# Attention's sums of squares: one whole-width square on ScalarE and a reduction on VectorE, or eight squares per head on ScalarE with accumulated sums

## The chip, the cores and the metric

The program runs on one core of a Trainium2 chip. The time is device microseconds of one execution; the runs of the kernel before gave 928.78 (median of three, 924.97 to 929.61). The engines are TensorE (PE, its weight loads apart as PEld), VectorE (DVE), ScalarE (ACT), GpSimd (POOL) and SyncE (SP, which here only issues DMAs).

## The reference, cut to what matters

A decoder layer of three blocks (attention, a retention-like mixing, a mixture of experts) over 32 sequences of 64 tokens with 256 channels. The change is in the attention, in how queries and keys are normed. Each of the 16 heads of 128 channels is scaled by the reciprocal root of its own mean square, per token:

```
def rmsnorm(x, w):
    return x * jax.lax.rsqrt(jnp.mean(x * x, axis=-1, keepdims=True) + EPS) * w

q  = (hidden_states @ Wq + bq).reshape(B, S, NH, HD).transpose(0, 2, 1, 3)
q  = apply_rope(rmsnorm(q, qn_w), pos)
lk = (hidden_states @ Wlk + blk).reshape(B, S, NH, HD).transpose(0, 2, 1, 3)
lk = apply_rope(rmsnorm(lk, kn_w), pos)
ls = jnp.einsum('bhsd,bhtd->bhst', q, lk) * scale
```

So for each token and head a sum of 128 squares of the query and one of the key is needed before the pair is transposed and multiplied into scores.

## The kernel before, in words

The 2048 tokens are 16 tiles of 128. A tile has four steps (g = 0 to 3), one for each group of four heads, so there are 64 steps, s = 0 to 63. A step takes its four heads of queries and of keys (512 columns each) through a software pipeline: projected and biased in step s, rotated and scaled one step later, transposed, scored and softmaxed two later, multiplied with the values three later, and with the output weights four later. Every engine runs the stages of several steps in a fixed order, written by hand, and semaphores that count steps tie the engines together. Tiles 2 to 15 run in a loop; the first two and the last are written out.

In one step the engines do the following, in this order. Lines are those of the profile.

TensorE: transposes the rotated queries (L648) and keys (L651) of the step before last; output product (L661); transposes probabilities (L678); scores (L691, L694), which need both transposes copied to SBUF by ScalarE (`kT_copied`); projects the new queries (L630, 6 matmuls, `q_proj`); context product (L707); projects the new keys (`k_proj`) and values (`v_proj`) (L630, 12 matmuls).

ScalarE: copies of the transposes (L727 for queries, L729 for keys); copies of turned probabilities (L744); exponential (L756); context copy (L759); the square of all eight heads in one instruction of 1024 columns (L764); copy of the values (L766).

VectorE: in step 0 of a tile first the split of the next tile's tokens into high and low parts (L778, L780); the sums of squares over 128 columns, eight at once (L791, `summed_sq`); the second half of the rotation (L796, `rotated`); maxima and their subtraction (L812 to L816); query bias (L825, `q_biased`); sums of exponentials and the probabilities (L831 to L843); key bias (L848, `k_biased`); first half of the rotation (L853). In step 3 it also adds and norms the tile's output rows (L801 to L806, L861).

GpSimd: rotation products of queries and keys (L888, two instructions, after both biases); the sum of squares plus epsilon (L896, which waits for `summed_sq`, and counts `ms_ready`); its power -0.5 (L899); the scaling of queries and keys in place (L903, which also waits for `rotated`, and counts `normed`, on which TensorE's next transposes wait); copies of the compressed keys (L912).

The tile `qk_b` holds one step's biased queries and keys, `squares` the 1024 squares, and `ss` the eight sums, eight columns of a tile named stats. None of the three is doubled.

Of the kernel before, what the change touches and what calls it, by code (L numbers as in the profile page):

```python
# [18 lines left out]
ALU = mybir.AluOpType  # L19
ACT = mybir.ActivationFunctionType  # L20
AX_X = mybir.AxisListType.X
# [6 lines left out]
NH, HD = 16, 128  # L28
G = 4
# [39 lines left out]
def heads(ap, n):  # L69

    return ap.rearrange("p (h d) -> p h d", h=n)
# [17 lines left out]
def wait(eng, sem, value):  # L89

    if not (isinstance(value, int) and value <= 0):
        eng.wait_ge(sem, value)
# [398 lines left out]
def attention(nc, a, scratch, mem, banks):  # L491
# [5 lines left out]
    def carve(n):  # L497
        cursor[0] += n
        return mem["arena"][:, cursor[0] - n:cursor[0]]

    qk_b = carve(2 * GW)
    squares = carve(2 * GW)
# [23 lines left out]
    ss, inv = stats[:, 8:16], stats[:, 16:24]  # L526
# [6 lines left out]
    with ExitStack() as ctx:  # L533
        def sem(name):
            handle = ctx.enter_context(nc.semaphore(name))
            mem["used"].append(handle.num)
            return handle
# [1 line left out]

        q_proj, k_proj, v_proj = sem("q_proj"), sem("k_proj"), sem("v_proj")  # L540
        q_biased, k_biased, v_copied = sem("q_biased"), sem("k_biased"), sem("v_copied")
        squared, summed_sq, ms_ready, inv_ready = sem("squared"), sem("summed_sq"), sem("ms_ready"), sem("inv_ready")
        cos_part, sin_part, rotated, normed = sem("cos_part"), sem("sin_part"), sem("rotated"), sem("normed")
        q_turned, k_turned, qT_copied, kT_copied = sem("q_turned"), sem("k_turned"), sem("qT_copied"), sem("kT_copied")
        ck_placed, scored, maxed, s_shifted = sem("ck_placed"), sem("scored"), sem("maxed"), sem("s_shifted")
# [13 lines left out]
        def has(s0, g, lag):  # L559

            return not isinstance(s0, int) or 0 <= s0 + g - lag < STEPS

        def tiles(eng, tile):


            tile(0, 0)
            tile(1, ST)
            with eng.Fori(2, TILES) as t:
                tile(t, t * ST)
            tile(TILES, STEPS)  # L570

        @block.sync
        def _(sp):
            xT = a["xT"].rearrange("(k p) (t n) -> t p k n", p=P, n=P)
            xr = a["x"].rearrange("(t p) d -> t p d", p=P)
            cwr = scratch.rearrange("(t r) n -> t r n", r=P)

            def at(view, t):
                return view[t] if isinstance(t, int) else view[bass.ds(t, 1)][0]

            def tokens(t):

                wait(sp, x_split, t - 1)
                sp.dma_start(x_t, at(xT, t)).then_inc(x_loaded, 16)

            def rest(t):

                wait(sp, h_summed, t)
                sp.dma_start(x_res, at(xr, t)).then_inc(res_loaded, 16)

                wait(sp, o_ready, t)
                sp.dma_start(cw_t, at(cwr, t)).then_inc(cw_loaded, 16)

            rows_of = mem["routed_rows"].rearrange("(t p r) d -> t p r d", p=P, r=8)
            nothing = mem["wds_raw"][:, :, :].rearrange("p i d -> p (i d)")[:, 0:XD].unsqueeze(1).to_broadcast([P, 8, XD])

            def clear(t):

                sp.dma_start(at(rows_of, t), nothing).then_inc(mem["cleared"], 16)

            store_cw(sp, scratch, mem, 1)
            tokens(1)

            sp.wait_ge(mem["cw_stored"], 16 * 2 * NC)
            rest(0)
            clear(0)
            with sp.Fori(1, TILES - 1) as t:
                tokens(t + 1)
                rest(t)
                clear(t)  # L610
            for t in range(TILES - 1, ROWS // (8 * P)):
                clear(t)
            rest(TILES - 1)

            sp.dma_start(first_ctx(mem), a["ctxT"].rearrange("(h p) n -> p h n", p=P)[:, :, 0:P]).then_inc(mem["ctx_loaded"], 16)

            sp.wait_ge(q_biased, STEPS)
            sp.wait_ge(k_biased, STEPS)
            for k in range(KD):
                load_raw(sp, a, mem, "gateT", k)  # L620
# [97 lines left out]
        @block.scalar  # L718
        def _(act):
            def tile(t, s0):  # L720
                for g in range(ST):
                    s = s0 + g
                    if has(s0, g, 2):

                        wait(act, q_turned, s - 1)
                        wait(act, scored, s - 2)
                        nc.scalar.activation(qT, bank_t0[:, :], ACT.Copy).then_inc(qT_copied, 1)  # L727
                        wait(act, k_turned, s - 1)
                        nc.scalar.activation(kT[(g + 2) % ST][:, :, :, 0:S],  # L729
                                             bank_t1[:, :].rearrange("p (h b k) -> p h b k", h=G, b=2),  # L730
                                             ACT.Copy).then_inc(kT_copied, 1)
                    if has(s0, g, 3):

                        wait(act, p_turned, s - 2)
                        if g == 2:

                            wait(act, pc_turned, t)
                        wait(act, ctx_ready, s - 3)
                        if isinstance(t, int) and t == 0 and g == 3:
                            act.wait_ge(zeroed, 5)  # L740
                        src = bank_p[:, 0:256].rearrange("p (a q) -> p a q", a=2)
                        for hj in range(2):
                            for b in range(2):
                                last = nc.scalar.activation(pT[b * S:(b + 1) * S, hj::2, b * S:(b + 1) * S],  # L744
                                                            src[hj * S:(hj + 1) * S, :, b * S:(b + 1) * S], ACT.Copy)
                        last.then_inc(pT_copied, 1)
                        if g == 2:
                            wait(act, o_ready, t - 1)
                            for b in range(2):
                                nc.scalar.activation(pcT[b * PC:(b + 1) * PC, b * S:(b + 1) * S],  # L750
                                                     bank_p[0:PC, 256 + b * S:256 + (b + 1) * S], ACT.Copy)
                            nc.scalar.activation(sinkT[SINK0:SINK0 + NH, :], bank_p[PC:PC + NH, 256:256 + P],
                                                 ACT.Copy).then_inc(pcT_copied, 1)
                    if has(s0, g, 2):
                        wait(act, s_shifted, s - 1)
                        nc.scalar.activation(e_sb, shifted, ACT.Exp, scale=SCALE).then_inc(exped, 1)  # L756
                    if has(s0, g, 3):
                        wait(act, ctx_ready, s - 2)
                        nc.scalar.activation(ctxT, bank_t0[:, :], ACT.Copy, scale=0.5).then_inc(ctx_copied, 1)  # L759
                    if has(s0, g, 0):  # L760
                        wait(act, q_biased, s + 1)
                        wait(act, k_biased, s + 1)
                        wait(act, summed_sq, s)
                        nc.scalar.activation(squares, qk_b, ACT.Square).then_inc(squared, 1)  # L764
                        wait(act, v_proj, s + 1)
                        nc.scalar.activation(v_sb[g], bank_v[:, :], ACT.Copy).then_inc(v_copied, 1)  # L766
            tiles(act, tile)

        @block.vector
        def _(dve):  # L770
# [11 lines left out]
            def tile(t, s0):  # L782
                for g in range(ST):
                    s = s0 + g
                    if g == 0 and has(s0, 0, 0) and not (isinstance(t, int) and t == 0):
                        split(t)
                    if has(s0, g, 1):

                        wait(dve, squared, s)
                        wait(dve, ms_ready, s - 1)  # L790
                        nc.vector.tensor_reduce(ss, heads(squares, 2 * G), AX_X, ALU.add).then_inc(summed_sq, 1)  # L791
                        r = rot[(g + 1) % 2]
                        wait(dve, cos_part, s)
                        wait(dve, sin_part, s)
                        rr = heads(r, 2 * G)[:, :, 0:ROT]
                        nc.vector.tensor_tensor(rr, rr, heads(rot_part, 2 * G), ALU.add).then_inc(rotated, 1)  # L796
# [21 lines left out]
                    if has(s0, g, 0):  # L818

                        if isinstance(t, int) and t == 0 and g < 2:  # L820
                            dve.wait_ge(bias_loaded[g], 32 if g == 0 else 32 * (ST - 1))
                        wait(dve, squared, s)
                        wait(dve, sin_part, s)
                        wait(dve, q_proj, s + 1)
                        nc.vector.tensor_tensor(qk_b[:, 0:GW], bank_q[:, :], mem["qk_bias"][:, 0, g * GW:(g + 1) * GW],  # L825
                                                ALU.add).then_inc(q_biased, 1)
# [1354 lines left out]
```

## Time and profile before

| | us |
|---|---|
| median of three runs | 928.78 |
| the profiled execution | 928.95 |
| its span | 927.0 |
| TensorE busy | 852.9 (92%) |
| VectorE busy | 686.5 (74%) |
| GpSimd busy | 598.9 (65%) |
| ScalarE busy | 459.3 (50%) |

The attention takes the stretch from about 52 us to about 651 us; prologue before it, mixing and feed-forward behind it. A row of the timeline gives the start in us from the span's start, the time it took, engine and line, what it writes and reads, the count, and in brackets how long the engine stood idle before it and what ended that. A stretch where an engine's row has no bracket is one where it went from one instruction to the next.

### The profile page before, as it was taken

The page shows a single profiled execution, that of the slowest core. Times are in us where ns is not written, and L with a number is a line of the kernel's source. Part 1 is how long each engine was busy: PE and PEld are TensorE (multiplying, and loading weights), DVE is VectorE, ACT ScalarE, POOL GpSimd, SP SyncE. Part 2 cuts the span into 40 slices and gives each one's busy share as a digit, 9 for nine tenths or more (in the row PEclk, how much of TensorE's full clock was granted, in tenths as well). Part 3 has the DMA queues.
Part 4 walks back from the last instruction along what each step waited for, and adds up shares of the span by engine and source line. Part 5 has one row for each costly group of instructions (what it writes and reads, how often), then busy time and mean ns, then how long its engine had stood idle before and what let it go on. Part 6 is the DMA issues. An engine that isn't in the chain of part 4 may idle for free. (4 is left out here: it accounts for less than half of the span.)

```text
span 927.0 us, 18156 instructions
## 1 busy us (share of the span) xinstructions
PE 852.9 (92%) x5811; PEld 714.1 (77%) x5818; DVE 686.5 (74%) x1582; ACT 459.3 (50%) x1007; POOL 598.9 (65%) x777
## 2 busy tenths in 40 slices
PE   2989999999999999999999999997899888899980
PEld 1767888888888888888888888886776667799970
DVE  5769788798888887887988888874475667555546
ACT  0625554555545554545555455454344655366643
POOL 3068787877877878878778788783071377244432
PEclk9999999999999999999999999999999998999996
DMA  9850202012022021020220220602620012244453
GB/s 318 284 168 8 57 7 64 15 47 63 0 63 57 6 63 46 17 63 2 61 63 0 63 57 6 148 17 79 166 91 1 24 52 75 81 117 126 121 176 136
DMA packets 56942, 69.63 MB, mean 75 GB/s; under 512 B 5686, under 2 KB 51430, under 8 KB 56006
## 3 DMA queue, kind: packets, MB, share of 16 engines
q1 hardware_dynamic: 50054, 58.23, 22.4%
q0 software_dynamic: 3472, 9.35, 2.7%
q10 hardware_dynamic: 3376, 1.54, 0.6%
q8 instruction: 22, 0.36, 0.2%
q14 instruction: 18, 0.15, 0.1%
HBM read 37.61 MB, written 31.50 MB: 75 GB/s over the span
## 5 line engine op out<-in xcount | busy, mean ns | idle before, releaser
L630 PE MATMUL psum<-w_split,x_parts 128*128 128x512 f32 x1152 | 297.3, 403 | 2.4 <-PEq L197 2.4
L630 PEld LDWEIGHTS psum<-w_split,x_parts 128*128 128x128 f32 x1152 | 209.5, 190 | 40.9 <-issue 2.5
L888 POOL TENSOR_TENSOR arena<-arena,rot_s 128x256 f32<-128x256 f32 x128 | 157.7, 1252 | 68.8 <-issue 35.8
L764 ACT ACTIVATE arena<-arena 128x1024 f32<-128x1024 f32 x64 | 68.0, 1063 | 126.4 <-DVE arena L848 126.4
L899 POOL TENSOR_TENSOR stats<-stats 128x8 f32<-128x8 f32 x64 | 123.1, 1924 | 5.0
L903 POOL TENSOR_TENSOR arena<-arena,stats 128x1024 f32<-128x1024 f32 x64 | 122.2, 1910 | 5.0
L661 PE MATMUL psum<-wo,arena 128*128 128x256 f32 x512 | 122.3, 382 | 1.4 <-ACT arena L759 1.4
L744 ACT ACTIVATE arena<-psum 64x128 f32<-64x128 f32 x256 | 69.2, 270 | 69.6 <-PE psum L678 67.2
L661 PEld LDWEIGHTS psum<-wo,arena 128*128 128x128 f32 x512 | 93.1, 192 | 12.0 <-ACT arena L759 1.8
L853 DVE TENSOR_TENSOR arena<-arena,rot_c 128x1024 f32<-128x1024 f32 x64 | 78.4, 1226 | 8.4
L791 DVE TENSOR_REDUCE stats<-arena 128x8 f32<-128x1024 f32 x64 | 77.6, 1213 | 0.0
L2105 POOL DMA_INDIRECT y_rows<-arena x39 | 37.4, 959 | 58.3 <-ACT arena L1741 58.0
L707 PEld LDWEIGHTS psum<-arena 128*128 128x128 f32 x512 | 66.9, 191 | 7.8 <-ACT arena L744 2.6
L707 PE MATMUL psum<-arena 128*128 128x128 f32 x512 | 67.9, 275 | 2.0 <-ACT arena L744 2.0
L759 ACT ACTIVATE arena<-psum 128x512 f32<-128x512 f32 x64 | 38.2, 598 | 38.6 <-PE psum L707 38.5
L825 DVE TENSOR_TENSOR arena<-psum,qk_bias 128x512 f32<-128x512 f32 x64 | 44.1, 689 | 17.6 <-PE psum L630 17.6
L837 DVE TENSOR_TENSOR arena<-arena,stats 128x256 f32<-128x256 f32 x64 | 54.3, 848 | 2.2
L756 ACT ACTIVATE arena<-arena 128x276 f32<-128x276 f32 x64 | 27.7, 433 | 54.8 <-DVE arena L816 54.3
L796 DVE TENSOR_TENSOR arena<-arena 128x512 f32<-128x512 f32 x64 | 44.1, 690 | 14.4 <-POOL arena L888 14.4
L691 PE MATMUL psum<-arena 128*64 128x69 f32 x1024 | 45.0, 229 | 7.6 <-ACT arena L729 7.6
L848 DVE TENSOR_TENSOR arena<-psum,qk_bias 128x512 f32<-128x512 f32 x64 | 44.0, 688 | 10.7 <-PE psum L630 10.7
L691 PEld LDWEIGHTS psum<-arena 128*64 128x64 f32 x1024 | 36.2, 136 | 19.5 <-issue 18.5
(271 smaller groups left out, 1685.2 us busy)
## 6 DMA issues: line engine op xcount, KB each, us to landing
routed_rows<-wds_raw SPq DMA_DIRECT2D x17, 1032.0 KB, 7.3
arena<-routed_rows SPq DMA_DIRECT2D x39, 129.0 KB
arena<-y_rows SPq DMA_DIRECT2D x8, 512.0 KB, 4.6
x<-in_x SPq DMA_DIRECT2D x1, 2048.0 KB, 9.1
wo<-in_Wo SPq DMA_DIRECT2D x1, 2048.0 KB, 16.1
arena<-in_Wq SPq DMA_DIRECT2D x1, 2048.0 KB, 20.7
arena<-in_Wlk SPq DMA_DIRECT2D x1, 2048.0 KB, 17.3
arena<-in_Wlv SPq DMA_DIRECT2D x1, 2048.0 KB, 7.5
```

The lines of the kernel that those rows point to most:

```text
L630: last = nc.tensor.matmul(bank[:, :], xs[:, k, :], w_split[:, i, part, k, g * GW:(g + 1) * GW], start=n == 0, stop=n == 5)
L661: nc.tensor.matmul(bank_o[:, 0:D], ctxT[:, j * P:(j + 1) * P], wo[:, g * G + j, :], start=g == 0 and j == 0, stop=False)
L691: nc.tensor.matmul(bank_s[b * S:(b + 1) * S, j * NK:(j + 1) * NK], qT[:, j * P + b * S:j * P + (b + 1) * S], kT[(g + 2) % ST][:, j, b, :], ...
L707: last = nc.tensor.matmul(bank_t0[:, j * P:(j + 1) * P], v_sb[(g + 1) % ST][:, j * HD:(j + 1) * HD], pT[:, j, :], start=True, stop=True)
L744: last = nc.scalar.activation(pT[b * S:(b + 1) * S, hj::2, b * S:(b + 1) * S], src[hj * S:(hj + 1) * S, :, b * S:(b + 1) * S], ACT.Copy)
L764: nc.scalar.activation(squares, qk_b, ACT.Square).then_inc(squared, 1)
L791: nc.vector.tensor_reduce(ss, heads(squares, 2 * G), AX_X, ALU.add).then_inc(summed_sq, 1)
L837: nc.vector.tensor_tensor(heads(p_loc, G), e_sb[:, :, 0:S], over(rsums[:, 0:G], S), ALU.mult)
L853: nc.vector.tensor_tensor(rot[g % 2].rearrange("p (i h d) -> p i h d", i=2, h=G), qk_b.rearrange("p (i h d) -> p i h d", i=2, h=G), mem["r ...
L888: last = nc.gpsimd.tensor_tensor(halves(part[:, i]), halves(src[:, i, :, 0:ROT])[:, :, ::-1, :], mem["rot_s"][:, i, :].rearrange("p (a b) ...
L899: nc.gpsimd.tensor_tensor(inv, ms, neg_half, ALU.pow).then_inc(inv_ready, 1)
L903: nc.gpsimd.tensor_tensor(r, r, over(inv, HD), ALU.mult).then_inc(normed, 1)
```

## The change

ScalarE no longer squares the 1024 columns in one instruction. It squares each head by itself, 128 columns, and lets the instruction also write the sum over its columns into that head's column of `ss`. The four heads of queries go as soon as `q_biased` is there, the four of keys wait for `k_biased`. The eighth counts `summed_sq`. The reduction on VectorE is gone, and so is the semaphore `squared`. ScalarE takes over VectorE's wait on `ms_ready` (the sums of the step before must have been read before they are overwritten), and VectorE's wait ahead of the query bias is now for `summed_sq` instead of `squared`. Lines behind the new loop are moved by four, on VectorE below the reduction by one.

```
-                        wait(act, k_biased, s + 1)
-                        wait(act, summed_sq, s)
-                        nc.scalar.activation(squares, qk_b, ACT.Square).then_inc(squared, 1)
+                        wait(act, ms_ready, s)
+                        for h in range(2 * G):
+                            if h == G:
+                                wait(act, k_biased, s + 1)
+                            last = nc.scalar.activation(squares[:, h * HD:(h + 1) * HD], qk_b[:, h * HD:(h + 1) * HD], ACT.Square,
+                                                        accum_out=ss[:, h:h + 1])
+                        last.then_inc(summed_sq, 1)
                         wait(act, v_proj, s + 1)
...
-                        wait(dve, squared, s)
-                        wait(dve, ms_ready, s - 1)
-                        nc.vector.tensor_reduce(ss, heads(squares, 2 * G), AX_X, ALU.add).then_inc(summed_sq, 1)
                         r = rot[(g + 1) % 2]
...
-                        wait(dve, squared, s)
+                        wait(dve, summed_sq, s)
                         wait(dve, sin_part, s)
                         wait(dve, q_proj, s + 1)
```

ScalarE's queue in the loop, before: context copy, square, value copy, then the copies of the next step's transposes.

```order
 L759 ACTIVATE arena<-psum 128x512 [waits ctx_ready]
 L92 REGISTER_ALU
 L764 ACTIVATE arena<-arena 128x1024 [waits summed_sq,k_biased,q_biased]
 L766 ACTIVATE arena<-psum 128x512 [waits v_proj]
 L727 ACTIVATE arena<-psum 128x512 [waits scored,q_turned]
 L729 ACTIVATE arena<-psum 128x8x64 [waits k_turned]
```

And now, the same place:

```order
 L759 ACTIVATE arena<-psum 128x512 [waits ctx_ready]
 L92 REGISTER_ALU
 L766 ACTIVATE arena,stats<-arena 128x128 [waits ms_ready,q_biased]
 L766 ACTIVATE arena,stats<-arena 128x128 x3
 L766 ACTIVATE arena,stats<-arena 128x128 [waits k_biased]
 L766 ACTIVATE arena,stats<-arena 128x128 x3
 L770 ACTIVATE arena<-psum 128x512 [waits v_proj]
 L727 ACTIVATE arena<-psum 128x512 [waits scored,q_turned]
 L729 ACTIVATE arena<-psum 128x8x64 [waits k_turned]
```

One instruction has become eight, four of them ahead of the wait for the keys; what stands behind them is the same.

VectorE's queue from the end of a tile's written-out step 2 to the start of step 3's maxima, where nothing but the reduction has gone. Before:

```order
 L848 TENSOR_TENSOR arena<-psum,qk_bias 128x512 [waits k_proj]
 L853 TENSOR_TENSOR arena<-arena,rot_c 128x1024 [waits k_biased,q_biased,k_turned]
 L791 TENSOR_REDUCE stats<-arena 128x8 [waits ms_ready,squared]
 L796 TENSOR_TENSOR arena<-arena 128x8x64 [waits sin_part,cos_part]
 L812 TENSOR_REDUCE stats<-psum 128x4 [waits exped,scored]
```

And now:

```order
 L849 TENSOR_TENSOR arena<-psum,qk_bias 128x512 [waits k_proj]
 L854 TENSOR_TENSOR arena<-arena,rot_c 128x1024 [waits k_biased,q_biased,k_turned]
 L797 TENSOR_TENSOR arena<-arena 128x8x64 [waits sin_part,cos_part]
 L813 TENSOR_REDUCE stats<-psum 128x4 [waits exped,scored]
 L814 TENSOR_REDUCE stats<-psum 128x4
```

The reduction and its two waits have left the queue, and the second half of the rotation follows the first.

## Rows read from the trace of the kernel before

**Rows 1.** Windows: busy us (instructions) of PE, PEld, DVE, ACT, POOL; clock, DMA

```profile
300.00:400.00 100.00, 98.92 (x685) 83.15 (x684) 85.27 (x182) 52.84 (x120) 81.07 (x104) 1.00 0.12 30
...
600.00:640.00 40.00, 37.48 (x264) 31.20 (x262) 28.36 (x64) 20.94 (x48) 29.55 (x38) 0.96 0.18 61
```

**Rows 2.** Waits of PE: line, what it waited for, us in total, times, longest

```profile
PE psum L691 <- ACT arena L729: 7.6, 16, 1.9
...
PE psum L648 <- POOL arena L903: 2.3, 2, 1.8
```

**Rows 3.** Timeline of PE, attention's last full tile and its drain

```profile
593.76 0.70 PE L691 MATMUL psum<-arena 128*64 128x69 f32 x16
...
602.16 0.38 PE L678 MATMUL psum<-ident,arena 128*128 128x128 f32 x2
602.90 0.70 PE L691 MATMUL psum<-arena 128*64 128x69 f32 x16 [0.36 <-ACT arena L729]
...
611.71 0.70 PE L691 MATMUL psum<-arena 128*64 128x69 f32 x16
...
634.59 0.96 PE L648 MATMUL psum<-ident,arena 128*128 128x128 f32 x4 [1.81 <-POOL arena L903]
```

**Rows 4.** Timeline of ACT, steps 3, 0 and 1 around the same tile

```profile
588.30 0.60 ACT L759 ACTIVATE arena<-psum 128x512 f32<-128x512 f32 x1 [0.76 <-PE psum L707]
...
592.38 0.60 ACT L729 ACTIVATE arena<-psum 128x512 f32<-128x512 f32 x1
...
597.01 0.60 ACT L759 ACTIVATE arena<-psum 128x512 f32<-128x512 f32 x1 [0.18 <-PE psum L707]
600.28 1.06 ACT L764 ACTIVATE arena<-arena 128x1024 f32<-128x1024 f32 x1 [2.68 <-DVE arena L848]
601.25 0.58 ACT L766 ACTIVATE arena<-psum 128x512 f32<-128x512 f32 x1
...
602.20 0.60 ACT L729 ACTIVATE arena<-psum 128x512 f32<-128x512 f32 x1
...
610.22 0.60 ACT L729 ACTIVATE arena<-psum 128x512 f32<-128x512 f32 x1
```

**Rows 5.** Timeline of DVE, step 0 of the tile and two rows of step 2

```profile
593.59 1.21 DVE L791 TENSOR_REDUCE stats<-arena 128x8 f32<-128x1024 f32 x1
...
597.64 1.80 DVE L837 TENSOR_TENSOR arena<-arena,stats 128x256 f32<-128x256 f32 x1
...
599.52 0.68 DVE L848 TENSOR_TENSOR arena<-psum,qk_bias 128x512 f32<-128x512 f32 x1
...
615.44 0.47 DVE L837 TENSOR_TENSOR arena<-arena,stats 128x256 f32<-128x256 f32 x1
...
616.34 0.69 DVE L848 TENSOR_TENSOR arena<-psum,qk_bias 128x512 f32<-128x512 f32 x1 [0.28 <-PE psum L630]
```

**Rows 6.** Timeline of POOL, step 0 of the tile and of the drain

```profile
590.63 2.44 POOL L888 TENSOR_TENSOR arena<-arena,rot_s 128x256 f32<-128x256 f32 x2 [1.97 <-DVE arena L848]
594.95 0.51 POOL L896 TENSOR_TENSOR stats<-stats 128x8 f32<-128x8 f32 x1 [1.88 <-DVE stats L791]
...
597.26 1.90 POOL L903 TENSOR_TENSOR arena<-arena,stats 128x1024 f32<-128x1024 f32 x1
...
630.32 0.51 POOL L896 TENSOR_TENSOR stats<-stats 128x8 f32<-128x8 f32 x1 [0.69 <-DVE stats L791]
```

**Rows 7.** Lines and forms: line, engine, shapes, count, busy us, mean ns

```profile
L756 ACT ACTIVATE arena<-arena 128x276 f32<-128x276 f32 x64 | 27.7, 433 | 54.8 <-DVE arena L816 54.3
...
L272 ACT ACTIVATE arena<-arena 128x16 f32<-128x16 f32 x1 | 0.2, 218 | 5.3 <-DVE arena L354 5.3
```

**Rows 8.** Instructions of one line on DVE, with an accumulated sum: ns

```profile
L393 DVE DVE_READ_ACCUMULATOR2_ANT arena<- x1: 82/82/82, 40.7 to 40.7; 128x1 f32 x1
```

**Rows 9.** Timeline of PE, the first steps of the attention

```profile
65.11 0.70 PE L691 MATMUL psum<-arena 128*64 128x69 f32 x16 [0.74 <-ACT arena L729]
...
73.11 0.70 PE L691 MATMUL psum<-arena 128*64 128x69 f32 x16 [1.88 <-ACT arena L729]
```

More of the change, by code:

```diff
@@ L541, in attention @@
         q_biased, k_biased, v_copied = sem("q_biased"), sem("k_biased"), sem("v_copied")
-        squared, summed_sq, ms_ready, inv_ready = sem("squared"), sem("summed_sq"), sem("ms_ready"), sem("inv_ready")
+        summed_sq, ms_ready, inv_ready = sem("summed_sq"), sem("ms_ready"), sem("inv_ready")
         cos_part, sin_part, rotated, normed = sem("cos_part"), sem("sin_part"), sem("rotated"), sem("normed")
```

## The prediction

> **What bounds the kernel now.** I read the windows first. In a stretch of 100 us in the middle of the attention TensorE is busy for 98.92, VectorE for 85.27, GpSimd for 81.07 and ScalarE for 52.84 [rows 1]. TensorE sets the pace there, so the 1.21 us of VectorE that each step loses [rows 5] are worth nothing by themselves. What is to be had is TensorE's idle time, and the list of its waits says where that is: 7.6 us in 16 waits of the scores L691 for ScalarE's copy of the turned keys, L729, and 2.3 us in two waits of the transposes L648 for GpSimd's scaling, L903 [rows 2].
>
> The timelines place them. Of the 16 waits two belong to the filling of the pipeline, 0.74 and 1.88 us [rows 9]. The other 14 come once a tile, in step 1, and are 0.36 us each, as at 602.90 [rows 3]; 14 x 0.36 = 5.0, and with 0.74 and 1.88 this is the 7.6. In the other three steps of a tile the scores start without a wait.
>
> Why step 1? The copy that they wait for ends at 602.20 + 0.60 = 602.80, and L691 starts 0.10 later [rows 3, 4]. It is the end of a row on ScalarE without a gap: square at 600.28, value copy at 601.25, key copy at 602.20 [rows 4]. The square waited 2.68 us for step 0's key bias, L848, which VectorE ran at 599.52 with no idle time before it [rows 4, 5]; in step 2 the same L848 waits for TensorE instead [rows 5]. So in step 0, and only there, VectorE is late, by its own queue: it splits the next tile's tokens, then sums squares at 593.59, and its product L837 takes 1.80 us there against 0.47 in step 2 [rows 5]. During those 1.80 us, 597.64 to 599.44, GpSimd runs L903, 597.26 to 599.16 [rows 5, 6]; L837 ends just behind it. And L903 is late because L896 stood idle 1.88 us for VectorE's sum [rows 6].
>
> **The change part by part: VectorE and GpSimd in step 0.** The reduction goes, so L796 takes its place at 593.59 and is done before 594.8. GpSimd's rotation products end at 590.63 + 2.44 = 593.07; the sums will be there (ScalarE has them in the step before), so L896 starts at once, L903 2.31 us behind it (597.26 - 594.95) at about 595.4, and ends at 597.3 [rows 6]. That is ahead of L837, which starts at 597.64 at the latest. It should then take about 0.47 us, and the key bias is free of VectorE's queue at 598.2. Now the keys' projection is late next: in step 2 L848 runs, waiting for it, 616.34 - 611.71 = 4.63 us after the scores began; the order is the same in step 0, which gives 593.76 + 4.63 = 598.39 [rows 3, 5]. The key bias thus moves from 599.52 to 598.39, 1.13 us earlier. In steps 1 to 3 VectorE loses its 1.21 us to waits for TensorE and GpSimd, and nothing moves.
>
> **ScalarE: eight squares for one.** Call c the time from one square with its sum to the next. The trace shows no such pair on ScalarE. From 433 ns for 276 columns and 218 for 16, 128 columns take 218 + 112 x 215/260 = 311 ns [rows 7]. Neighbours overlap by about 0.1: after the square of 1.06 us the next starts 0.97 later [rows 4]. That leaves 0.21 for a square. Reading the sum out is a small instruction of its own on VectorE, of 82 ns [rows 8]; on ScalarE it lies between nothing and the 218 ns of the smallest instruction in rows 7. So c is between 0.21 (the read hidden) and 0.53 (both in full, no overlap); with the 82 ns it is 0.29 with overlap and 0.39 without. I take 0.34, nearest to the pair on VectorE, the only one shown.
>
> From the key bias to the value copy there were 0.97 us; there will be 4c = 1.36, so key copies come 0.39 later than they would. What room is there? Step 3: the key copy ends at 592.98, could be followed by L691 at 593.08, and L691 runs at 593.76 without a wait, so 0.68 [rows 3, 4]. Step 1's: 610.92 against 611.71, so 0.79 [rows 3, 4]. Step 2's is larger, as TensorE adds two short products there. From 4c - 0.97 = 0.68 follows c = 0.41. The other limit is ScalarE's own queue, where eight squares follow the context copy of 588.30: 588.80 + 8c must not pass 591.43 (the value copy's old start, 0.95 ahead of 592.38 as 601.25 is of 602.20) by more than 0.68, which is again c = 0.41 [rows 4]. In step 0, key squares start at 598.39 + 0.76 = 599.15; the key copy then ends 4c + 1.55 later, and with 0.10 more must be there when TensorE is free at 602.16 + 0.38 = 602.54 [rows 3, 4]: c below 0.43. At c = 0.34 all four steps have room, and the 0.36 us wait is gone with 0.3 to spare.
>
> A rule of the Trainium skill speaks against this part: by the section on the TRN2 errata in VectorE: DVE Perf Modes, ScalarE and VectorE instructions that read SBUF pay a fixed cost each, so tiles should hold 512 elements or more. Its figure of 224 + 128 cycles at 1.2 GHz would make a square 293 ns, near the 311 above; if the read paid the fixed cost as well, c would be an estimated 0.48. The overlap that rows 4 show says less; no row here decides it for pairs.
>
> **The waits that move.** ScalarE's new wait on `ms_ready` comes behind the context copy of 597.01, and L896 was done by 595.5 even when it was late [rows 4, 6]; behind that wait are queued the value copy and the key copy, but it costs nothing as long as it is met. VectorE's wait ahead of the query bias is met one step early, as before. DMA issues are untouched.
>
> **Sum**, against the profiled execution's 928.95 (its span is 927.0, and the median of the runs, 928.78, is next to it): 14 waits of 0.36, -5.0. Filling: the 1.88 us wait [rows 9] hangs on the same square and grows by 0.39 (-0.1 to 1.15 over the range of c); the 0.74 us wait hangs on the transposes and stays. Drain: TensorE's 1.81 us wait for L903 [rows 3] shrinks by the 0.69 that L896 waited for the reduction, less some 0.1 for the new hand-over [rows 6], -0.6. Together -5.2: 923.7, or 0.56% less.
>
> **Rivals.** A: the pair costs more, ScalarE becomes the bound (slower). By the queue of rows 4 the waits behind the late squares, at c = 0.48, are 0.53 for step 3's (588.80 + 3.84 against 591.43 + 0.68), 0.42 for step 1's, which have 0.11 more room, and 0.46 for step 0's (597.51 + 3.84 against 602.54 - 1.65); less the 0.36 that was there, 1.05 a tile, or 15.8 over 15 tiles: 945. At 0.53 it is 2.25 a tile, 963. At c = 0.435 the waits add up to the old 0.36 and the time stays; it decides from there, and is past 0.5% from 0.45. For it: eight small instructions with reads have never shown their price here. Against it: the overlap in rows 4 and the 82 ns in rows 8. The errata section of the Trainium skill's VectorE: DVE Perf Modes, read as above, would end in this rival.
>
> B: the wait in step 1 stays (no change). If L903 does not come ahead of L837, or its 1.80 us has another cause, the key bias gains little, and the 0.39 of the squares is added or cancels: between 0 and +0.4 a tile, 929 to 934, likeliest 930. For it: VectorE's 1.80 is put down to GpSimd by nothing but the overlap of two rows. Against it: the two ends lie 0.28 us apart, and L837 is short wherever L903 runs elsewhere [rows 5, 6].
>
> C: all goes as said, but the clock gives or takes some. Over the drain's 40 us the granted clock was 0.96 [rows 1]: 1.6 us of full rate lost to a stretch at 1.2 instead of 2.4 GHz, in the stretch of the 1.81 us wait. A shorter wait may keep it at 2.4 GHz, 922; a shift of all that follows may bring such a stretch elsewhere, 925.5.
>
> **How the numbers follow.** Forecast with C's two ends 70% (922 to 925.5), A 14%, B 10%, c between 0.41 and 0.45 6% (925 to 933). The predicted time is the forecast's 923.7. The range takes in C's gain and some noise below, 920.5, and B and the in-between case above, 934; A beyond it and a little below are left out. About 0.5% (4.6 us) is what a measurement of this kernel can tell from no change, and the forecast lies just past it, so its 70% are split: faster 0.44, and within 0.5% 0.26 of it, to which B and the in-between case add 0.16 to make 0.42; slower 0.14 is A.
>
> **What would show it.** In the changed trace: no wait of L691 for the key copy in the loop, 8.78 us from step 0's scores to step 1's instead of 602.90 - 593.76 = 9.14 [rows 3]; the product now at L838 near 0.47 in step 0; L896 behind L888 without idle time; the squares 0.29 to 0.39 apart; the drain's wait near 1.2. It is wrong if the squares are 0.42 or more apart, if L691 waits in step 3 or 1, or if TensorE finds another wait that the list does not show now.

## The result, and the profile after

| | median us | runs |
|---|---|---|
| before | 928.80 (922.58 to 933.05) | 14 |
| after | 921.96 (916.79 to 926.43) | 14 |

The ratio is 0.9931, with a 95% interval of 0.9913 to 0.9948: faster by 0.69%, where 923.7 and 0.56% were forecast. The profiled execution of the changed kernel took 926.43, the slowest of its 14, for a reason that the clock shows (below); its span is 924.3.

The list of TensorE's waits, in answer to [rows 2] (line, what it waited for, us in total, times, longest):

```profile
PE psum L691 <- ACT arena L729: 2.8, 2, 2.0
...
PE psum L648 <- POOL arena L904: 1.8, 2, 1.2
```

Of the 16 waits of the scores two are left, those of the filling (the first steps, in which the pipeline is not yet full). The 14 in the loop have gone. The timeline of TensorE from the same step 0 to the same step 2 as in [rows 3]:

```profile
589.48 0.38 PE L678 MATMUL psum<-ident,arena 128*128 128x128 f32 x2
589.79 0.70 PE L691 MATMUL psum<-arena 128*64 128x69 f32 x16
...
598.51 0.70 PE L691 MATMUL psum<-arena 128*64 128x69 f32 x16
...
607.30 0.70 PE L691 MATMUL psum<-arena 128*64 128x69 f32 x16
...
629.56 0.66 PE L648 MATMUL psum<-ident,arena 128*128 128x128 f32 x4 [1.19 <-POOL arena L904]
```

From step 0's scores to step 1's there are now 8.72 us instead of 9.14, and the wait in the drain (the steps behind the last tile, which empty the pipeline) is 1.19 instead of 1.81.

VectorE in that step 0, in answer to [rows 5]:

```profile
589.61 0.69 DVE L797 TENSOR_TENSOR arena<-arena 128x512 f32<-128x512 f32 x1
...
593.52 0.45 DVE L838 TENSOR_TENSOR arena<-arena,stats 128x256 f32<-128x256 f32 x1
...
594.43 0.69 DVE L849 TENSOR_TENSOR arena<-psum,qk_bias 128x512 f32<-128x512 f32 x1 [0.30 <-PE psum L630]
```

GpSimd there, in answer to [rows 6]:

```profile
586.66 2.43 POOL L889 TENSOR_TENSOR arena<-arena,rot_s 128x256 f32<-128x256 f32 x2 [1.95 <-DVE arena L849]
589.05 0.24 POOL L897 TENSOR_TENSOR stats<-stats 128x8 f32<-128x8 f32 x1
...
591.28 1.90 POOL L904 TENSOR_TENSOR arena<-arena,stats 128x1024 f32<-128x1024 f32 x1
```

L897 follows the rotation products without idle time; the scaling L904 ends at 593.18, ahead of the product L838, which takes 0.45 us instead of 1.80; the key bias L849 now waits for TensorE, 594.43 - 589.79 = 4.64 us after the scores began.

ScalarE's four squares of keys and the value copy behind them, in answer to [rows 4], from its timeline:

```profile
595.15 0.31 ACT L766 ACTIVATE arena<-arena 128x128 f32<-128x128 f32 x1 [0.35 <-DVE arena L849]
595.37 0.19 ACT L766 ACTIVATION_READ_ACCUMULATOR arena<-arena 128x1 f32 x1
595.47 0.29 ACT L766 ACTIVATE arena<-arena 128x128 f32<-128x128 f32 x1
...
596.25 0.18 ACT L766 ACTIVATION_READ_ACCUMULATOR arena<-arena 128x1 f32 x1
596.34 0.57 ACT L770 ACTIVATE arena<-psum 128x512 f32<-128x512 f32 x1
```

From the first square to the value copy there are 1.19 us (0.97 before), and the queries' squares are over 0.35 us before the key bias comes. The bracket on the first row is that spare time. All 512 pairs, by line (min, median, max in ns):

```profile
L766 ACT ACTIVATE arena<-arena x512: 292/298/313, 53.4 to 623.5; 128x128 f32<-128x128 f32 x171
L766 ACT ACTIVATION_READ_ACCUMULATOR arena<-arena x512: 185/188/194, 53.6 to 623.7; 128x1 f32 x171
```

And the window of [rows 1] from the middle of the attention (busy us of PE, PEld, DVE, ACT, POOL):

```profile
300.00:400.00 100.00, 100.00 (x689) 83.72 (x687) 68.03 (x171) 68.39 (x285) 81.27 (x105) 1.00 0.12 30
```

The profile shows no idle time of TensorE there any more. VectorE went from 85.27 to 68.03 and ScalarE from 52.84 to 68.39, which by itself is worth nothing (for VectorE, e2 below shows it).

Where the time went, from the scores' rows in both timelines. Fourteen tiles, from step 0 of the second tile (81.81 before, 83.83 after) to step 0 of the last written-out stretch (593.76 and 589.79):

```profile
81.81 0.70 PE L691 MATMUL psum<-arena 128*64 128x69 f32 x16
```

```profile
73.49 0.70 PE L691 MATMUL psum<-arena 128*64 128x69 f32 x16 [2.03 <-ACT arena L729]
...
83.83 0.70 PE L691 MATMUL psum<-arena 128*64 128x69 f32 x16
```

The first fence is of the kernel before, the second of the changed one. 511.95 us have become 505.96: -5.99, or 0.43 a tile. The filling costs 0.38 more (73.49 against 73.11; 0.22 of it is there at its first scores, 65.33 against 65.11, and 0.15 is the longer wait), the drain's wait 0.62 less. Together -6.2, against a difference of the medians of -6.84, whose interval goes from 4.8 to 8.1. The two profiled executions lie only 2.7 us apart in span (927.0 and 924.3): that of the changed kernel has more stretches at 1.2 GHz, one of them at 74 us, where 73.49 to 83.83 takes 10.34 us and the same step before takes 8.70.

### The profile page after: what moved, and what is told of

Read it like the earlier page. It is cut to its first block and busy times, and to the rows that moved or that the text cites. A ratio compares the mean times of both kernels' runs of the same rounds, so it can differ in the third digit from the quotient of the medians.

```text
span 924.3 us, 19009 instructions
## 1 busy us (share of the span) xinstructions
PE 855.5 (93%) x5818; PEld 716.5 (78%) x5818; DVE 592.8 (64%) x1518; ACT 550.1 (60%) x1967; POOL 593.2 (64%) x777
## 5 line engine op out<-in xcount | busy, mean ns | idle before, releaser
L766 ACT ACTIVATE arena<-arena 128x128 f32<-128x128 f32 x512 | 151.5, 299 | 32.7 <-DVE arena L849 23.1
L900 POOL TENSOR_TENSOR stats<-stats 128x8 f32<-128x8 f32 x64 | 128.2, 2004 | 5.0
L904 POOL TENSOR_TENSOR arena<-arena,stats 128x1024 f32<-128x1024 f32 x64 | 122.3, 1911 | 5.0
L766 ACT ACTIVATION_READ_ACCUMULATOR arena<-arena 128x1 f32 x512 | 96.6, 189 | 0.0
L849 DVE TENSOR_TENSOR arena<-psum,qk_bias 128x512 f32<-128x512 f32 x64 | 44.2, 691 | 19.6 <-PE psum L630 19.6
L813 DVE TENSOR_REDUCE stats<-psum 128x4 f32<-128x256 f32 x64 | 27.2, 425 | 43.3 <-PE psum L694 42.4
L1556 PE MATMUL psum<-w_split,ffn_parts 128*128 x234 | 48.7, 344 | 2.5 <-DVE ffn_parts L1966 2.5
L691 PE MATMUL psum<-arena 128*64 128x69 f32 x1024 | 45.0, 229 | 2.8 <-ACT arena L729 2.8
```

Of the source, the lines that this page charges most:

```text
L691: nc.tensor.matmul(bank_s[b * S:(b + 1) * S, j * NK:(j + 1) * NK], qT[:, j * P + b * S:j * P + (b + 1) * S], kT[(g + 2) % ST][:, j, b, :], ...
L766: last = nc.scalar.activation(squares[:, h * HD:(h + 1) * HD], qk_b[:, h * HD:(h + 1) * HD], ACT.Square, accum_out=ss[:, h:h + 1])
L900: nc.gpsimd.tensor_tensor(inv, ms, neg_half, ALU.pow).then_inc(inv_ready, 1)
L904: nc.gpsimd.tensor_tensor(r, r, over(inv, HD), ALU.mult).then_inc(normed, 1)
L1556: last = nc.tensor.matmul(b_gu[b % 2][:, 0:2 * EF].rearrange("p (i n) -> p i n", i=2), src[:, k, :], gu[:, :, p, k, bass.ds(e * EF, EF)], ...
```

## The experiments

All times are medians; the kernel before ran on the same chip beside them, with 926.76 for e1 to e4, 927.29 for e5 and e6, and 928.44 for e7 to e9. The changed kernel ran only beside the 928.80 above, so between rounds the ratio is the safer comparison, and a difference of 2 us between two medians says little. Step 0 is the time from the scores of a tile's step 0 to those of step 1, 14 tiles the stretch above, both from the trace; the clock is the median over the runs of the mean granted clock of each.

| kernel | us | ratio (95%) | clock | step 0, us | 14 tiles, us |
|---|---|---|---|---|---|
| before | 926.76 to 928.80 | 1 | 0.978 to 0.980 | 9.14 | 511.95 |
| after | 921.96 | 0.9931 (0.9913 to 0.9948) | 0.978 | 8.71 | 505.96 |
| e1_late_squares | 954.45 | 1.0304 (1.0265 to 1.0342) | 0.976 | 9.39 | 533.47 |
| e2_reduction_kept | 921.39 | 0.9950 (0.9929 to 0.9971) | 0.978 | 8.71 | 505.96 |
| e3_pool_late | 928.16 | 0.9996 (0.9970 to 1.0022) | 0.9725 | 8.71 | 506.25 |
| e4_split_alone | 924.97 | 0.9983 (0.9961 to 1.0005) | 0.9795 | 8.93 | 508.91 |
| e5_fill | 921.07 | 0.9941 (0.9921 to 0.9960) | 0.978 | 8.71 | 505.96 |
| e6_both | 927.62 | 1.0003 (0.9980 to 1.0026) | 0.9775 | 9.04 | 510.67 |
| e7_pool_later | 925.60 | 0.9984 (0.9960 to 1.0008) | 0.9775 | 9.03 | 510.65 |
| e8_late_in_loop | 921.39 | 0.9931 (0.9906 to 0.9956) | 0.977 | 8.71 | 506.11 |
| e9_late_in_drain | 924.34 | 0.9948 (0.9926 to 0.9971) | 0.9775 | 8.71 | 505.96 |

The theory: step 0's key bias came late because GpSimd's scaling lay beside VectorE's product, and it lay there because the sums came late. The rival: VectorE was simply short of 1.2 us in step 0. The diffs are against the changed kernel, unless said otherwise.

**VectorE gets its reduction back.**

```
+                        wait(act, reduced, s)
...
+                        wait(dve, summed_sq, s)
+                        nc.vector.tensor_reduce(stats[:, 72:80], heads(squares, 2 * G), AX_X, ALU.add).then_inc(reduced, 1)
```

> The changed kernel with a reduction over the 1024 squares put back on VectorE where it stood, of the same size, its result unused; GpSimd still takes the sums that ScalarE accumulates. So VectorE has its old work, and GpSimd its new timing. Theory (what the change gave is that GpSimd's scaling in step 0 comes early and no longer lies beside VectorE's product): the product in step 0 stays near 0.5 us, the key bias waits for TensorE, no wait of the scores in the loop; 921.5 to 923. Rival (what it gave is VectorE's 1.2 us in step 0): the key bias is 1.1 us later again, the scores wait some 0.4 to 0.6 in step 1, 928 to 931.

921.39, and no wait in the loop. VectorE's timeline in step 0:

```profile
589.30 1.21 DVE L796 TENSOR_REDUCE stats<-arena 128x8 f32<-128x1024 f32 x1
590.43 0.68 DVE L801 TENSOR_TENSOR arena<-arena 128x512 f32<-128x512 f32 x1
...
593.36 0.46 DVE L842 TENSOR_TENSOR arena<-arena,stats 128x256 f32<-128x256 f32 x1
...
594.11 0.69 DVE L853 TENSOR_TENSOR arena<-psum,qk_bias 128x512 f32<-128x512 f32 x1
```

The reduction takes its 1.21 us, the product is short all the same, and the key bias starts 4.63 us after the scores (589.48 in TensorE's timeline) as without it. GpSimd's scaling now waits 0.37 us for the second half of the rotation, but it still ends at 593.16, ahead of the product. VectorE's work in step 0 is not what the change took off the path. That rival falls.

**GpSimd late in step 0.**

```
+                        if g == 0:
+                            nc.gpsimd.tensor_tensor(stats[:, 80:88], rms_eps, neg_half, ALU.pow)
                         wait(pool, inv_ready, s - 1)
                         wait(pool, summed_sq, s)
```

> The changed kernel with one more power instruction of 128x8 on GpSimd in step 0 of each tile, ahead of L897, its result unused, some 1.9 us. So VectorE is rid of the reduction, and GpSimd's scaling is about as late against the scores as before. Theory (GpSimd's timing is what counts): VectorE's product in step 0 is back at 1.6 to 1.8 us, the key bias comes 0.8 to 1.1 us later, the scores of step 1 wait 0.3 to 0.5 us, 14 times; 926 to 928.5. Rival (VectorE's 1.2 us count): the product stays near 0.5 or the key bias is on time all the same, 922.

GpSimd and VectorE in step 0, each from its timeline (the scores begin at 589.26):

```profile
592.18 1.90 POOL L906 TENSOR_TENSOR arena<-arena,stats 128x1024 f32<-128x1024 f32 x1
```

```profile
592.99 1.37 DVE L838 TENSOR_TENSOR arena<-arena,stats 128x256 f32<-128x256 f32 x1
```

The time is the theory's, but not for the theory's reason. The power moved the scaling from 1.49 to 2.92 us after the scores, the product was long again, 1.37 us, and the key bias came 5.18 us after the scores instead of 4.64. That is 0.54 later. In the changed kernel the key copy ended 0.62 us ahead of the scores of step 1, and 0.10 of that is the hand-over, so it had 0.52 of room; here it ends 0.10 ahead of them. The delay just fitted: no wait in the loop, 506.25 us for the 14 tiles. What cost the time lies outside the 14 tiles, at a lower clock (e8 and e9 below take it apart).

**GpSimd later still, in the loop alone.**

```
+                        if g == 0 and not (isinstance(t, int) and t == TILES):
+                            nc.gpsimd.tensor_tensor(stats[:, 80:88], rms_eps, neg_half, ALU.pow)
+                            nc.gpsimd.tensor_tensor(stats[:, 72:80], rms_eps, rms_eps, ALU.add)
+                            nc.gpsimd.tensor_tensor(stats[:, 88:96], rms_eps, rms_eps, ALU.add)
```

> The changed kernel with the unused power of 128x8 and two unused additions of 128x8 on GpSimd ahead of L897 in step 0 of the tiles in the loop, none in the drain. The power alone moved the key bias by 0.54 us, which the 0.61 us of room at the key copy just took up; the additions put GpSimd's scaling where it was before the change, some 3.5 us after the scores. Theory (GpSimd's timing counts): VectorE's product 1.8 us, the key bias 1.1 later, the scores of step 1 wait 0.4 to 0.5 again; from the first waiting-free scores of tile 1 to those of step 60 some 512 us instead of 505.96; 926 to 929. Rival (VectorE's 1.2 us in step 0 count): 506 and 922.

GpSimd, VectorE and TensorE in step 0, each from its timeline:

```profile
597.50 1.90 POOL L908 TENSOR_TENSOR arena<-arena,stats 128x1024 f32<-128x1024 f32 x1
```

```profile
598.00 1.67 DVE L838 TENSOR_TENSOR arena<-arena,stats 128x256 f32<-128x256 f32 x1
...
599.76 0.68 DVE L849 TENSOR_TENSOR arena<-psum,qk_bias 128x512 f32<-128x512 f32 x1
```

```profile
594.27 0.70 PE L691 MATMUL psum<-arena 128*64 128x69 f32 x16
...
603.30 0.70 PE L691 MATMUL psum<-arena 128*64 128x69 f32 x16 [0.25 <-ACT arena L729]
```

The scaling ends at 599.40 and the product at 599.67; the key bias follows, 5.49 us after the scores; the wait is back, in a kernel whose VectorE has no reduction. The 14 tiles take 510.65, 4.7 more than the changed kernel and 1.3 less than before, 925.6 in all, just below the expected 926 to 929. The additions cost less time than was thought (the scaling starts at 3.23 us, not at 3.5), so the stretch came out 510.65 instead of 512. The theory holds: late GpSimd alone brings most of the old time in the loop back.

The kernel before shows the same in another step. In step 1 the scaling ends earlier against the product, and the product is longer only by what they share:

```profile
605.21 1.90 POOL L903 TENSOR_TENSOR arena<-arena,stats 128x1024 f32<-128x1024 f32 x1
```

```profile
606.62 0.77 DVE L837 TENSOR_TENSOR arena<-arena,stats 128x256 f32<-128x256 f32 x1
```

The ends, 607.11 and 607.39, are 0.28 us apart here too, as 599.16 and 599.44 are in step 0.

**Both.** The reduction of e2 and the power of e3 together.

> The changed kernel with both: the unused reduction on VectorE and the unused power instruction on GpSimd in step 0. Theory (GpSimd's timing makes VectorE's product long, and the reduction by itself is covered): the same as with the power alone or a little above, as the key bias hangs on the end of GpSimd's scaling either way: 926 to 929. Rival (the two add up, each with its own cost): the wait in step 1 grows past the 0.36 of before by the longer squares, 930 to 933.

927.62, the 14 tiles 510.67: between the two expectations' mechanisms it is the theory's, with the scaling from 3.24 to 5.14 us and the product ending at 5.42, and a wait in step 1 of 0.26, not above 0.36. The scaling is 0.32 later than in e3, and it does not wait for the second half of the rotation, which ends at 1.66. It follows GpSimd's power of the sums (the -0.5), which starts at 1.20 us as in e3 and takes 1.96 us instead of 1.64. In e6 the second half of the rotation, a reduction later, lies beside that power; that this makes it longer is argued from the overlap and not shown. Reduction and power each fit into the room alone (505.96 and 506.25), and not together. The expected time was taken from e3's, whose loop had lost nothing, so that the number fits is in part luck.

**The split without sums.** Against the kernel before:

```
-                        wait(act, k_biased, s + 1)
                         wait(act, summed_sq, s)
-                        nc.scalar.activation(squares, qk_b, ACT.Square).then_inc(squared, 1)
+                        for h in range(2 * G):
+                            if h == G:
+                                wait(act, k_biased, s + 1)
+                            last = nc.scalar.activation(squares[:, h * HD:(h + 1) * HD], qk_b[:, h * HD:(h + 1) * HD], ACT.Square)
+                        last.then_inc(squared, 1)
```

> The kernel before, its square split into eight of 128 columns, the queries' four as soon as their bias is done, without sums; the reduction stays on VectorE. Theory: step 0 is as late as before (reduction, GpSimd's scaling beside the product), and only ScalarE's own part shrinks, from 0.97 to 4 x 0.2 = 0.8 us; the wait of the scores in step 1 goes from 0.36 to about 0.2, worth 14 x 0.17 = 2.4: about 926.5. Rival (the split and the early squares are what helps): 922 and no wait.

VectorE and TensorE in step 0:

```profile
593.98 1.80 DVE L840 TENSOR_TENSOR arena<-arena,stats 128x256 f32<-128x256 f32 x1
...
595.86 0.68 DVE L851 TENSOR_TENSOR arena<-psum,qk_bias 128x512 f32<-128x512 f32 x1
```

```profile
590.11 0.70 PE L691 MATMUL psum<-arena 128*64 128x69 f32 x16
...
599.04 0.70 PE L691 MATMUL psum<-arena 128*64 128x69 f32 x16
```

The product is as long as before, and the key copy gains 0.20 us from ScalarE's four shorter squares: 8.93 us, 508.91 for the 14 tiles, half of what the whole change gives there. The changed kernel has no share in this gain: with the sums its four squares of keys take 1.19 us, more than the 0.97 of before. The ratio, 0.9983, can't be told from 1. TensorE still stands for the key copy, which ends 0.10 us ahead of the scores, and yet the row has no bracket: the step takes 0.21 us more than the 8.72 without a wait, but the matmul before is shown to its modelled end, 598.89, and the 0.15 us left are not listed.

**All squares late.**

```
+                        wait(act, k_biased, s + 1)
                         wait(act, ms_ready, s)
                         for h in range(2 * G):
-                            if h == G:
-                                wait(act, k_biased, s + 1)
```

> The changed kernel, except that all eight squares wait for the key bias; the order on ScalarE is the same. Theory (each step's key copy has little room ahead of TensorE's scores, 0.68 us behind step 3's squares, 0.79 behind step 1's, and TensorE pays for all that goes beyond): from the key bias to the value copy there are 8 x 0.293 = 2.34 us instead of the 0.97 of before, 1.37 more, so the scores wait about 0.7 behind step 3's squares, 0.6 behind step 1's and 0.6 behind step 0's, none behind step 2's; 1.9 a tile, 28 us over 15 tiles, about 950 us, 2.3% above the kernel before. Rival (the early squares of the queries don't matter, ScalarE is far from the bound with 68% busy): about 922, no wait of the scores.

954.45. TensorE's timeline, steps 2 and 3 and the next tile's steps 0 and 1:

```profile
597.58 0.70 PE L691 MATMUL psum<-arena 128*64 128x69 f32 x16 [0.52 <-ACT arena L729]
607.49 0.70 PE L691 MATMUL psum<-arena 128*64 128x69 f32 x16
616.90 0.70 PE L691 MATMUL psum<-arena 128*64 128x69 f32 x16 [0.63 <-ACT arena L729]
626.29 0.70 PE L691 MATMUL psum<-arena 128*64 128x69 f32 x16 [0.62 <-ACT arena L729]
```

Steps 3, 0 and 1 take 9.41, 9.39 and 9.39 us instead of 8.71, 8.72 and 8.79, step 2 as before 9.91: 0.70, 0.67 and 0.60 where 0.7, 0.6 and 0.6 were expected, 27.5 us over the 14 tiles. The eight pairs in series take 2.35 us (622.30 to 624.65 on ScalarE), as expected. So the room at the key copy was read rightly from the rows of before, and it is the early squares of the queries that make the accumulated sums affordable: in series with the keys' they cost more than four times what the change gains in the loop. The whole came 4 us above the expected 950. In part this is the filling, where the scores' wait grew from 2.03 to 3.25 us; the rest is not placed.

**Late in the loop, late in the drain.** The power of e3, once only in the tiles of the loop, once only in the drain.

> The changed kernel with the unused power on GpSimd in step 0 of the tiles in the loop, but not in the drain. Its loop showed no wait with the power (506.25 us for 14 tiles against 505.96), yet the whole took 928 with a mean clock of 0.9725 instead of 0.978. Theory (the longer wait in the drain, 2.4 us, brings the lower clock behind it): without it the clock is back at 0.978 and the time at 921.5 to 923. Rival (the loop's late scaling costs the time in some other way): 926 to 928.

> The changed kernel with the unused power on GpSimd in the drain alone, once. Theory (the wait of the transposes in the drain, 2.4 us instead of 1.2, costs 1.2 us by itself and more by the clock behind it): mean clock about 0.973, 926 to 928. Rival (only its own 1.2 us): clock 0.978 and 923.

Late in the loop: 921.39, clock 0.977, nothing lost. Late in the drain: 924.34, clock 0.9775, between the two expectations and some 2.4 above the changed kernel (3.0 above e8, of the same round), of which 1.2 is the longer wait itself. The row of e3 in the drain (e9 has 2.36 there):

```profile
630.25 1.12 PE L648 MATMUL psum<-ident,arena 128*128 128x128 f32 x4 [2.37 <-POOL arena L906]
```

In the profiled executions of e3 and e9 the granted clock is 0.66 from 629 to 634 us, and the step of the wait takes 9.13 and 9.29 us instead of 6.60. With the same wait of 2.37 us, e6's profile has a clock of 1.00 there and the step takes 7.78. The kernel before has 0.66 behind its wait of 1.81, e4 has 1.00 behind its wait of 1.80. So the longer wait costs 1.2 us, a stretch at 1.2 GHz behind it another 1.3 to 1.5, and the length of the wait does not decide whether it comes.

The loop, then, was not at fault in e3. The drain alone gives 2.4 of its 6.2 us, and its median clock (0.9725 against 0.978: 0.0055 of 925 us, 5 us) did not come back with either half. e3 also ran on another chip than e8 and e9. Why e3 had that clock, the runs leave open.

**Filling TensorE's gaps at the attention's ends.**

```
+                    drain = isinstance(t, int) and t == TILES
+                    if drain and g == 1:
+                        keep_running(nc, mem, bank_q, 17)
...
+                    if drain and g > 1:
+                        keep_running(nc, mem, bank_q, 10)
...
+                    if isinstance(t, int) and t == 0 and g == 3:
+                        keep_running(nc, mem, bank_o, 30)
...
+                    if drain and g < 3:
+                        if g == 0:
+                            pe.wait_ge(q_biased, STEPS)
+                        keep_running(nc, mem, bank_q, (5, 5, 20)[g])
```

> The changed kernel with idle stretches of TensorE at the attention's two ends filled by matmuls on constants whose results nobody reads (30 ahead of the scores that wait 2.03 us in the first tile, 67 in the gaps of the drain), which the kernel does elsewhere. In the profile of the changed kernel the granted clock was at 1.2 GHz for two stretches there, which cost 1.6 us each (74 and 641 us). Theory (the clock falls behind these gaps): both stretches are at 2.4 GHz, 3.3 us less where they occur; 918.5 to 921. Rival (the clock falls for other reasons, or the filling delays what it stands ahead of): 922 or more.

The windows at both ends, of the changed kernel and then of this one (the number behind the busy times is the granted clock):

```profile
60.00:100.00 40.00, 36.57 (x277) 31.14 (x276) 25.38 (x60) 25.58 (x113) 33.89 (x44) 0.96 0.10 21
600.00:650.00 50.00, 44.50 (x324) 36.51 (x322) 24.64 (x72) 26.08 (x97) 25.71 (x37) 0.97 0.12 44
```

```profile
60.00:100.00 40.00, 38.37 (x331) 32.97 (x329) 25.78 (x60) 26.32 (x113) 35.73 (x46) 1.00 0.06 14
600.00:650.00 50.00, 46.94 (x396) 39.55 (x395) 24.39 (x69) 27.10 (x99) 23.76 (x36) 1.00 0.18 62
```

With the gaps filled the clock is at 2.4 GHz in both stretches, as the theory has it. But this is one profiled execution, and others have as much without any filling: e4 shows 1.00 in both windows, e8 in the first, e7 in the second. So that the filling did it is not shown. The time hardly follows, 921.07 against 921.96, with intervals that overlap, and the median of the mean clock is the same 0.978. The profile of the changed kernel is that of its slowest run, and the two stretches need not be in the others. No version here beats the changed kernel beyond its interval.

## Why the prediction was right, point by point

**TensorE sets the pace, and 14 waits are what is to be had.** Right, and mis-sized: 14 x 0.36 = 5.0 was forecast, 5.99 came. The list of waits counts from the modelled end of the matmul before, and matmuls that don't wait start ahead of that end; L691 stands 0.31 us behind the start of L678 where it doesn't wait (589.48 to 589.79 after) and 0.74 where it does [rows 3], so a wait of 0.36 costs 0.43, and 14 of them 6.0. This is the term of the sum that was mis-sized, by a sixth; the times between starts would have given it.

**Why step 0 is late.** Right in its chain: sums late, scaling late, product long, key bias late; e2 and e7 show it from both sides. That the product ends just behind the scaling rested on the overlap of two rows; the runs bear it out. The forecast had the scaling end at 597.3 - 593.76 = 3.5 us after the scores, the key bias at 4.63; measured 3.39 and 4.64. Rival B, that the 1.80 us has another cause, falls with e7: wherever product and scaling overlap, the product ends about 0.28 us behind the scaling (5.68 behind 5.40 before, 5.40 behind 5.13 in e7, 5.10 behind 4.82 in e3).

**The price of a pair.** Taken as 0.34 us, measured 0.293 (595.15 to 596.34 is 1.19 for four, the first of them a little longer); it lay at the low estimate, 0.29. A square takes 298 ns and the read 188, not 82; but both overlap their neighbours by about 0.09. The section on the TRN2 errata in the Trainium skill's VectorE: DVE Perf Modes, by whose 224 + 128 cycles such a square is an estimated 293 ns, agrees with the rows on the length of one instruction; the 0.48 that was estimated from it for a pair does not hold for a row of them. That neighbouring instructions overlap by some 93 ns is in the Trainium skill's ScalarE: Activation LUTs, section What ACT_TABLE_LOAD costs, and the trace agrees, for the reads too. Rival A, with its point of turning at 0.435, stayed far off; e1 shows that the rooms from which it was worked out were right.

**Filling and drain.** The 1.88 us wait was to grow by 0.39 and grew by 0.15, in keeping with the cheaper pair (4 x 0.293 - 0.97 = 0.20). The drain's -0.6 is -0.62.

**The clock (C).** The stretch at 1.2 GHz beside the drain's wait did go from the profile, and others came, at 74 and 641 us: 0.96 and 0.97 in the windows above, in a profiled execution that was the slowest of 14. That the shorter wait did this is not shown, as the waits of e4 and e6 were as long without such a stretch. On the median the clock is 0.978 against 0.978 to 0.980 before, so the clock gave nothing and took at most some 2 us.

Net: the waits were put 1.0 us too low and the filling 0.24 us too high; both go the same way and make 923.7 into some 922.5. The other half microsecond to 921.96 is within the interval of the measurement, which by itself would not tell the forecast's -5.2 from the traces' -6.2.

## What to carry to other kernels

Moving work from the busier engine to the idler one gave nothing by itself here (VectorE's reduction could be put back for free); what paid was that a result came earlier to a third engine, whose long instruction then no longer lay beside another's. Before a whole instruction is split into small ones, work out how much room the copies behind it have in each step, and start the parts whose data are there early: the same eight squares take some 32 us more in series than in two parts. For the worth of a wait, compare start-to-start times with and without it; the listed idle time is too small by the overlap of the pipelined matmuls.

## What the runs showed of the hardware that was not expected

Reading ScalarE's accumulator takes 188 ns as an instruction but only 0.09 us of the queue (a pair every 0.293 us, a square alone every 0.20 in e4), so eight squares of 128 columns with their sums take 2.35 us of it in e1, against 0.97 for one of 1024 without.

A product of two SBUF tensors on VectorE (0.43 us with GpSimd idle, in step 3) that starts while GpSimd works on its 1024 columns ends 0.28 us after GpSimd does, whenever it began: it takes 1.80, 1.67, 1.37 and 0.77 us. The reduction over 1024 columns showed nothing of the kind: in the kernel before it took 1.21 us at 593.59, with GpSimd idle, and 1.21 at 601.48, beside the rotation products.

With one more GpSimd instruction per tile in loop and drain (e3) the loop stayed as it was, and the mean clock was 0.9725 instead of 0.978, which is 5 of the 6.2 us by which its median stands above the changed kernel's; neither half of it showed that alone (0.977 and 0.9775).
